# Causal mask of transposed attention scores: from selects on the exponentials to a product in the accumulation

## The diff under test

The select of GpSimd on the exponentials is taken out, with its semaphore. In its place each block of transposed scores on the diagonal gets a third product into the same PSUM columns, of the identity (bfloat16) with a 128 x 128 mask that holds -1e30 where the key is after the query. The exponential then gives 0 there. Two operations that make the bfloat16 identity and this mask are added to GpSimd's work before the pipeline, and the engines wait for them. The high parts now wait for `exp_done`.

```diff
+        mask_t = f16(cut(P // 2), P, dt=BF16)
+        identb = f16(cut(P // 2), P, dt=BF16)
...
-            sp.wait_ge(const_done, 1)
+            sp.wait_ge(const_done, 3)
...
+            g.tensor_copy(identb, identf).then_inc(const_done, 1)
+            g.affine_select(out=mask_t, in_=mask[:, 0:P], compare_op=ALU.is_ge, fill=NEG, base=0,
+                            pattern=[[1, P]], channel_multiplier=-1).then_inc(const_done, 1)
...
-            def low_then_tri(lo, mask_of):
-
-
-
-                (n, u), (m, w) = lo, mask_of
-                if live(m):
-                    pool.wait_ge(exp_done, count(m, 5, w + 1))
+            def low(n, u):
+
                 if live(n) and not (shared(n) and u in PL_DVE):
                     if u == 0:
                         wait(pool, av_mm, count(n, 2, -2))
                     ph_wait(pool, n, u)
                     g.tensor_tensor(Pl[:, n[1] % 2, u, :], P32[:, (5 * n[1] + u) % 4, :], Ph[:, n[1] % 2, u, :],
                                     ALU.subtract).then_inc(pl_done, 1)
-                if live(m):
-                    slot = (5 * m[1] + w) % 4
-                    if len(ST[w]) == 1:
-                        v, pattern = P32[:, slot, 0:P], [[1, P]]
-                    else:
-                        a = ST[w][1][2] // P
-                        v = P32[:, slot, :].rearrange("p (a q) -> p a q", q=P)[:, 0:a + 1:a, :]
-                        pattern = [[0, 2], [1, P]]
-                    g.affine_select(out=v, in_=v, compare_op=ALU.is_ge, fill=0.0, base=0, pattern=pattern,
-                                    channel_multiplier=-1).then_inc(tri_done, 1)
 
             def step(s):
                 m, n = minus(s, EXP), minus(s, EXP + 1)
-                low_then_tri((n, 3), (m, 0))
-                low_then_tri((n, 4), (m, 1))
+                low(n, 3)
+                low(n, 4)
                 for u in range(3):
-                    low_then_tri((m, u), (m, u + 2))
+                    low(m, u)
...
-                act.wait_ge(tri_done, count(m, 5, u + 1))
+                act.wait_ge(exp_done, count(m, 5, u + 1))
                 a.activation(Ph[:, m[1] % 2, u, :], P32[:, idx % 4, :], ACT.Identity).then_inc(pha_done, 1)
...
-                dve.wait_ge(tri_done, count(m, 5, u + 1))
+                dve.wait_ge(exp_done, count(m, 5, u + 1))
...
                     pe.matmul(dst, st[:, KHI, keys], st[:, QHL, rows], start=True, stop=False)
-                    mm = pe.matmul(dst, st[:, KLO, keys], st[:, QSH, rows], start=False, stop=True)
+                    pe.matmul(dst, st[:, KLO, keys], st[:, QSH, rows], start=False, stop=False)
+                    mm = pe.matmul(st_b[idx % 2][:, first:first + P], identb, mask_t, start=False, stop=True)
                 mm.then_inc(st_mm, 1)
```

More of the change, by code:

```diff
@@ L179, in build @@
         sn_mm, max_done, mt_mm, mrow_done = sem("sn_mm"), sem("max_done"), sem("mt_mm"), sem("mrow_done")
-        st_mm, exp_done, tri_done = sem("st_mm"), sem("exp_done"), sem("tri_done")
+        st_mm, exp_done = sem("st_mm"), sem("exp_done")
         pha_done, phd_done, pl_done, pld_done = sem("pha_done"), sem("phd_done"), sem("pl_done"), sem("pld_done")
@@ L404, in _ @@
             g.memset(dummy[:, 1:2], 0.0).then_inc(const_done, 1)
-            pool.wait_ge(const_done, 1)
+            pool.wait_ge(const_done, 3)
             for i, (hi, lo) in enumerate(((wqh, wql), (wkh, wkl), (wvh, wvl))):
@@ L603, in halves_high @@
                              bias=bias[:, i:i + 1]).then_inc(hi_done, 1)
-            act.wait_ge(const_done, 1)
+            act.wait_ge(const_done, 3)
             pipeline(act, step, prepare)
@@ L869, in k0 @@
                 return where(n)[0]
-            dve.wait_ge(const_done, 1)
+            dve.wait_ge(const_done, 3)
             pipeline(dve, step, prepare)
```

## The program it belongs to

```python
# attention: B, S, D = 4, 512, 128
q, k, v = x' @ Q_w + Q_b, x' @ K_w + K_b, x' @ V_w + V_b       # x' = layernorm(x), per head
logits = q k^T / sqrt(64)
logits = where(key > query, -100000.0, logits)                 # causal
x = x + (softmax(logits) @ v) @ O_w + O_b
# mixture of experts on layernorm(x)
gate = the two largest softmax(router logits), normalised; 0 for the other experts
h = x'' @ up_proj[e];  out_e = (silu(h[:, :D]) * h[:, D:]) @ down_proj[e]
x = x + sum over e of gate[e] * out_e
```

## Where the time went without the edit

| | before |
|---|---|
| device time, median of 3 | 427.58 us |
| span of the profiled execution | 424.4 us |
| TensorE matmul, busy | 353.9 us (83%) |
| VectorE, busy | 377.2 us (89%) |
| ScalarE, busy | 301.7 us (71%) |
| GpSimd, busy | 289.4 us (68%) |
| mean granted TensorE clock | 0.987 of full speed |

### One profiled run, no edit

One profiled execution on the slowest core, in us unless ns is written; L12 is line 12 of the kernel. 1 busy time (PEld: TensorE's weight loads), 2 busy tenths in 40 slices (PEclk: granted clock), 3 DMA queues, 4 the chain that ended last, 5 costly groups with the idle time before them and its releaser, 6 DMA issues.

```text
span 424.4 us, 14186 instructions
## 1 busy us (share of the span) xinstructions
PE 353.9 (83%) x4465; PEld 247.7 (58%) x4465; DVE 377.2 (89%) x1305; ACT 301.7 (71%) x566; POOL 289.4 (68%) x362
## 2 busy tenths in 40 slices
PE   0666799888899979989889998899778998699995
PEld 0233366556676656666566665567558974366663
DVE  6878799999999999999999999998984878999996
ACT  1576888788788798878878888888876525455552
POOL 8005788888788888788878888889787004356563
PEclk9969999999999999999999999999999998999999
DMA  7399533355333444333553334543300000000003
GB/s 183 75 214 227 121 77 77 81 111 109 78 74 74 102 96 99 74 74 82 108 107 75 74 74 92 110 98 76 107 4 2 3 2 2 0 0 0 0 2 99
DMA packets 42476, 32.50 MB, mean 77 GB/s; under 512 B 10032, under 2 KB 41936, under 8 KB 42448
## 3 DMA queue, kind: packets, MB, share of 16 engines
q1 hardware_dynamic: 42448, 32.14, 34.5%
HBM read 5.85 MB, written 1.05 MB: 16 GB/s over the span
## 4 chain that ended last, share of the span: by engine, by line
PE 45%; issue 19%; DVE 15%; POOL 8%; ACT 8%; DMA 2%; SPq 2%; DVEq 1%; ACTq 0%; POOLq 0%
PE bank L978 9%; PE bank L979 8%; PE bank L980 8%; POOL arena L424 5%; DVE arena L796 4%; PE bank L1080 4%; POOL arena L434 3%; PE bank L1067 3%; PE bank L1068 3%; ACT arena L534 3%; PE bank L1094 2%; PE bank L1096 2%; PE bank L1095 2%; PE bank L1134 2%; ACT arena L541 2%
## 5 line engine op out<-in xcount | busy, mean ns | idle before, releaser
L424 POOL TENSOR_TENSOR arena<-arena 128x512 f16<-128x512 f32 x152 | 177.4, 1167 | 46.7 <-ACT arena L534 43.0
L978 PE MATMUL bank<-arena 128*128 (+3 forms) x528 | 118.8, 260 | 40.0 <-DVE arena L796 30.6
L979 PE MATMUL bank<-arena 128*128 (+3 forms) x528 | 119.5, 259 | 0.0
L780 DVE CUSTOM_DVE_ANT_0 arena<-bank,arena 128x128 bf16<-128x128 f32 (+3 forms) x256 | 117.0, 485 | 1.6 <-issue 1.6
L980 PE MATMUL bank<-arena 128*128 (+3 forms) x528 | 117.8, 259 | 0.0
L534 ACT ACTIVATE arena<-bank 128x512 f32<-128x512 f32 x160 | 95.1, 595 | 7.4 <-PE bank L1068 3.4
L978 PEld LDWEIGHTS bank<-arena 128*128 128x128 f16 (+1 forms) x528 | 51.6, 98 | 63.9 <-DVE arena L796 30.3
L541 ACT ACTIVATE arena<-arena 128x512 f16<-128x512 f32 x128 | 80.7, 630 | 11.4 <-POOL arena L434 9.4
L1067 PE MATMUL bank<-arena 128*128 128x128 f16 (+3 forms) x256 | 74.9, 299 | 2.5 <-ACT arena L534 2.2
L451 POOL TENSOR_TENSOR arena<-arena 128x512 f16<-128x512 f32 x32 | 37.1, 1159 | 53.2 <-ACT arena L634 48.4
L434 POOL TENSOR_SCALAR_AFFINE_SELECT arena<-arena 128x256 f32<-128x256 f32 (+1 forms) x160 | 69.1, 433 | 3.7 <-ACT arena L534 3.7
(11 more groups left out here) (92 smaller groups left out, 577.1 us busy)
## 6 DMA issues: line engine op xcount, KB each, us to landing
arena<-arena SPq DMA_DIRECT2D x64, 192.0 KB, 2.8
arena<-arena SPq DMA_DIRECT2D x64, 128.0 KB, 2.5
arena<-arena SPq DMA_DIRECT2D x64, 64.0 KB, 2.5
arena<-in_L_attn_x_dram SPq DMA_DIRECT2D x4, 256.0 KB, 3.8
arena<-in_L_ffn_up_proj_dram SPq DMA_DIRECT2D x2, 512.0 KB, 5.7
out_dram<-arena SPq DMA_DIRECT2D x4, 256.0 KB, 2.3
arena<-in_L_attn_Q_w_dram SPq DMA_DIRECT2D x1, 512.0 KB, 5.2
arena<-in_L_attn_K_w_dram SPq DMA_DIRECT2D x1, 512.0 KB, 4.2
```

The lines of the kernel that those rows point to most:

```text
L424: g.tensor_tensor(Pl[:, n[1] % 2, u, :], P32[:, (5 * n[1] + u) % 4, :], Ph[:, n[1] % 2, u, :], ALU.subtract).then_inc(pl_done, 1)
L780: v.tensor_tensor_reduce(junk[:, idx % 2, first:first + n], sn_b[idx % 2][:, first:first + n], mask[:, S - n:S], -1.0 / SC, 3e38, ALU.add, ...
L978: pe.matmul(dst, ah, bh, start=first, stop=False)
L979: pe.matmul(dst, ah, bl, start=False, stop=False)
```

## Timing with the edit

The edit saved 6.7% of the run time.

The changed kernel takes 398.98 us (median of 4 runs, 398.44 to 399.38), the kernel before 427.81 us on the same chip: 28.8 us less, ratio 0.9334, 95% interval [0.931, 0.9357]. The forecast was 416 us, 407 to 425.

A forecast was written before the change was run, and what follows sets the result against it. The prediction took VectorE to set the attention pipeline's pace, with TensorE close behind. A step falling from 8.8 to 8.4 us over 31 steps saves 12 us, less about 0.5 us of setup: 416 us, range 407 to 425.

The forecast's parts named there:

- Who sets the pace, and which operation is held: Attention pipeline: VectorE sets the pace, busy 18.8 of 20 us; its cast is held for a whole GpSimd subtraction.
- The cast's new length: VectorE's one cast a step: from a median of 1.37 us to a mean near 0.75 us, 0.6 us less work.
- the stalls set against the gain: Pipeline step: TensorE and VectorE so close that some stalls remain, so 8.4 us is taken instead of 8.2 us.
- TensorE's floor: TensorE in the pipeline: with the added products its step cannot fall below 8.15 us.
- The eight added products: TensorE, each step: 8 x 0.06 = 0.45 us, held by its idle 1.1 us but without much to spare.
- The step before: Pipeline of the kernel before: 114 ScalarE exponentials in 200 us, five a step, give 8.8 us a step.
- The term of the sum: Pipeline step: from 8.8 to 8.4 us, 0.4 us x 31 steps = 12 us saved.
- GpSimd has slack, so taking its selects out alone brings little.: GpSimd in the pipeline: removing five selects, 2.0 us a step, brings little by itself; GpSimd busy 16.7 of 20 us.
- The setup: Before the pipeline starts: two more small GpSimd operations cost about 0.5 us.
- The way to the other side: Pipeline: cast still meets a whole subtraction, products delay each step; 6 us more, 434 us; slower by over 0.5%: 0.09.

The follow-up runs named there:

- the accumulating form: Kernel before with VectorE's cast of tile 3 written as a multiplication by 1.0 that also writes a running sum to a spare column; 411.66 us, ratio 0.9644.

## Looking back

### Why the prediction was wrong in size, with the right mechanism

**The main cause.** In the kernel before, VectorE is the fullest engine of the attention pipeline (idle for 0.53 us in a step of 8.98, TensorE for 1.1), and in 27 of 32 steps its cast of one 128 x 512 tile to float16 was held by a subtraction of GpSimd: about 1.37 us instead of 0.42. The cast waited for a select of GpSimd, whose end let the cast and GpSimd's next subtraction start within 0.1 us of each other. With the selects gone the cast averages 0.63 us. In the kernel before, with every select kept and only the cast put in a form that GpSimd does not hold (0.69 us in each of 32 steps), the time fell from 427.3 to 411.7 us: the hold is worth 15.6 us, more than half of the 28.8 us. In the changed kernel, with selects put back on a spare tile that nobody waits for, it rose from 399.0 to 409.7 us, and the cast to 0.98 us. By its size the longer cast would account for that (0.35 us x 31 steps = 10.8 us), but this is a match of sizes and not a proof. That the wait for the select is what made the hold so regular was not isolated: with selects that nobody waits for, the cast averaged 0.51 us in one run and 0.98 us in another.

What the traces show of the hold is this: the cast ended 0.28 us after the subtraction in whose time it began (211.02 after 210.74 before, 169.57 after 169.29 after the change), and the accumulating form took 675 to 689 ns in all 32 steps, beside running subtractions too (173.72 to 174.41 beside 173.65 to 174.81). What in the engines holds the cast, and why this form escapes it, no run showed.

**Who sets the pace, and which operation is held.** The prediction named VectorE and the cast's 1.37 us, and forecast a faster kernel. For the kernel before that was right: the cast in a form that is not held is alone worth 15.6 us. In the changed kernel the pace is no longer VectorE's in the main: of the profile's chain of waits from 100 to 260 us at least 85% lies on TensorE, and of four casts only one is on it.

**The cast's new length.** Predicted near 0.75 us, measured 0.63 us in the steady part: 0.74 us less, where 0.6 us were put in the sum.

**The step that failed: the stalls set against the gain.** The prediction put TensorE's floor at 8.15 us a step and VectorE's at 8.2, added 0.2 us of stalls because they were so close, and so took 8.4 us: a gain of 0.4 us a step where the cast alone gave 0.6. Measured are 8.13 us, within 0.02 us of the floor put for TensorE, and no new stall: VectorE's idle time went from 8.98 - 8.45 = 0.53 us a step to 8.13 - 7.71 = 0.42 us. The eight added products were charged at 0.45 us against TensorE's gap; without them the changed kernel took 394.5 us, 4.5 us or 0.14 us a step less, so about a third of that charge was in the pace.

**The step before.** The prediction had 8.8 us, from counting exponentials in a 200 us window. Two casts four steps apart give 8.98 us; the window reached past 281 us, where the last steps are shorter (8.60 and 8.15 us between the casts at 281.25, 289.85 and 298.00). The term of the sum was thus 8.8 - 8.4 = 0.4 us, and is 8.98 - 8.13 = 0.85 us, times 31 steps 26 us. Of the 17 us that the forecast missed, the stalls are (8.4 - 8.13) x 31 = 8.4 us and the step before (8.98 - 8.8) x 31 = 5.6 us. In VectorE's time the 0.85 us is made up of 0.74 us of the cast, 0.05 us of a copy of 2 columns every fourth step (0.37 to 0.16 us), 0.11 us of VectorE's idle time, less 0.05 us of other VectorE work.

**"GpSimd has slack, so taking its selects out alone brings little."** Put too low. Its slack was real (16.7 of 20 us busy), but its time also decides where its subtractions lie when VectorE wants to cast: the selects on a spare tile cost 10.7 us with no one waiting for them. Even with the cast out of reach of GpSimd, narrower selects, which leave most of the mask out, took 4.4 us off (411.7 to 407.3 us).

**The setup.** Half a microsecond was added for two more operations of GpSimd ahead of the pipeline. No such loss shows: the first cast starts 1.9 us earlier (48.9 to 47.0 us). Why the start-up gains was not traced.

**The way to the other side**, 434 us with the cast still meeting a whole subtraction, did not occur: no cast of the 32 took over 0.74 us.

**What stays open.** The cast that is not held gives 411.7 us and the changed kernel 399.0 us. In the step the difference is 0.23 us (8.36 to 8.13): 0.10 us of VectorE's work (7.81 to 7.71) and 0.13 us of its idle time. Of the 12.7 us narrower selects took 4.4 us (407.3 us). How much of the rest is GpSimd's time, and how much the select's place between the exponential and the high part, was not separated.

### What to carry to other kernels

When VectorE is the fullest engine and GpSimd runs beside it, look at the spread of VectorE's copies and casts between SBUF tiles: a median of three times the minimum (1371 against 415 ns) pointed to a hold here. Look also for an event that releases both engines: here the end of a select let both start within 0.1 us of each other, and 27 of 32 casts took 1.30 to 1.38 us. The cast was shortened without touching GpSimd, by a form that GpSimd did not hold, although that form takes longer than the cast at its best (0.69 us and 0.08 us for its accumulator against 0.42 us). Test it with such a run: it alone told the hold's worth (15.6 us) from the rest. Read the step of a pipeline from two starts of one operation a whole pattern apart, and don't charge a stall for two engines being equally full until a row shows one.

### What the runs showed of the hardware that was not expected

- Adding work made the kernel faster. With eight more products a step and all else kept, 418.6 us against 427.3 us, most likely because three casts of four slipped ahead of the subtraction.
- Who comes first was a matter of 0.1 us. In the kernel before with the products added, the cast that started at 118.50, 0.09 us ahead of the subtraction, took 0.43 us and the subtraction 1.35 us instead of 1.16. The one that started 0.02 us behind it took 1.42 us.
- A tiny operation was held as well. VectorE's copy of 128 x 2 numbers took 0.16 us in the changed kernel (169.49 to 169.65, just before a subtraction began), and 1.12 us in the kernel before with the products added, where it started 0.15 us behind a subtraction (109.58 after 109.43) and ended with it (110.70, the subtraction 110.68). ScalarE stands behind it: its waits for that copy came to 10.0 us in 160 us in the kernel before and to 3.2 us in the one after. Most of each wait of 2.0 us before is the held cast in front of the copy (1.37 us; the copy itself took 0.37 us). These are the waits of both (total us, times, longest us):

```profile
ACT arena L602 <- DVE arena L832: 10.0, 5, 2.0
```

```profile
ACT arena L592 <- DVE arena L822: 3.2, 5, 0.6
```

- A TensorE row that is full (159.65 of 160 us after) did not mean that TensorE alone set the pace: eight products, charged at 0.45 us a step, gave back 0.14 us when they were left out, while TensorE's row still read 158.05 of 160 us.
